# Normalising the exponentials in place on GpSimd, and transposing them plainly on TensorE

## The chip, the cores and the metric

One core of one Trainium2 chip runs the whole kernel. The metric is the device time of one execution in microseconds (us), shown as the median over runs. Engines are called by their names or by the profile's short ones: TensorE (PE, its weight loads PEld), VectorE (DVE), ScalarE (ACT), GpSimd (POOL), SyncE (SP).

## The reference, cut to what matters

The kernel computes one adaLN transformer layer on two batches of 512 tokens of width 256, in fp32: modulated layer norm, attention with 16 heads of width 16, and a mixture of 8 experts. The change lies in the attention, of which this is the core:

```python
logits = jnp.einsum('bnth,bnsh->bnts', q, k)
logits = _cross_head_proj(logits, pre_qw1, pre_qw2, pre_kw1, pre_kw2, pre_qdd, pre_kdd)
logits = jnp.where(mask, logits, jnp.finfo(jnp.float32).min)
probs = jax.nn.softmax(logits, axis=-1)
probs = _cross_head_proj(probs, post_qw1, post_qw2, post_kw1, post_kw2, post_qdd, post_kdd)
o = jnp.einsum('bnts,bnsh->bnth', probs, v)

def _cross_head_proj(inputs, qw1, qw2, kw1, kw2, qdd, kdd):
    h_q = jnp.einsum('bnts,btin->btsi', inputs, qw1)
    out = inputs + jnp.einsum('btsi,btin->bnts', h_q, qw2)
    h_k = jnp.einsum('bnts,bsin->btsi', inputs, kw1)
    out = out + jnp.einsum('btsi,bsin->bnts', h_k, kw2)
    ...
```

So the probabilities of every head are needed three times after the softmax: in sums over heads with weights of the query (h_q), in sums over heads with weights of the key (h_k), and in the product with the values. The softmax divides each row (one query of one head) by its sum.

## The kernel before, in words

For each of the two batches the attention runs over 8 pairs of heads (q) and, within a pair, over 4 tiles of 128 queries (t). One such step is called u, 32 to a batch, with t = u % 4 and q = u // 4; j is the head within the pair. Because of the causal mask tile t holds P * (t + 1) = 128 to 512 columns of keys, kept in the triangular tile `XH`. Each engine has an order of its own, written out by hand, and semaphores tie them together:

- TensorE at u: `logits(u)` (L1221, L1229; L1229 multiplies by the diagonals `DG` that GpSimd makes), `transposes(u-5)` (L1241), `values(u-6)` (L1254), after every second pair `own_transposes` (L1262).
- ScalarE at u: `products(u+1)` (L639, L641), `transposed(u-5)`, which copies the transposed tile out of PSUM (L661), `exponentials(u)`, in place in `XH`, with row sums in `rowsum` (L652).
- VectorE at u: `sums_inverted(u-1)`, the reciprocal `rsum` of the row sums (L901), `logits(u)`, which reads the logits out of PSUM and takes the row minimum (L891), `key_sums(u-5)` (L924), `query_sums(u-1)` (L912), and after every second pair `own_outputs` (L933, L934).
- GpSimd at u: `sum_weights(u-1)` (L471, L474), `diagonals(q+1, t)` for the next pair (L463; none in the last pair), `masked_terms(u+1)` (L482), and at the end of a batch `value_factors` (L490).

Nothing divides by the row sum directly. `sum_weights` folds the reciprocal in twice. L471 multiplies the two query weights of each head by `rsum` into the small tile `w1r`, which `query_sums` uses as the scalar of its multiply-add. L474 spreads `rsum` over the identity into two diagonal matrices, 128x256 elements in `RD_T`, and `transposes` multiplies each 128x128 block of exponentials by such a diagonal, which transposes it and scales it in one product.

`transposes(u)` with s = u % 4 handles key tile s of the pair, that is the blocks of query tiles t = s to 3, so 4 - s blocks for each head: 20 blocks for a pair, 320 in all. `key_sums` reads the transposed tile from PSUM (4 - s blocks wide) and adds to `Hk` in SBUF. `query_sums` reads `XH` (t + 1 blocks wide) and `Hp`, both in SBUF, and adds to `Hp`. Each of the two issues four instructions a step.

Before the attention, L1170 transposes tiles plainly on TensorE, L448 and L453 are copies on GpSimd, and L415 fills a tile. L1208 seeds the PSUM banks with the mask.

## Time and profile before

| what | value |
| --- | --- |
| time, median of 3 runs (lowest to highest) | 676.83 us (674.4 to 677.9) |
| the profiled execution's own time | 674.0 us |
| its span, first to last instruction | 672.2 us |
| busy share of the span: PE, DVE, ACT, POOL | 88%, 73%, 50%, 33% |
| mean granted TensorE clock | 0.949 |

Between the span and the profiled execution's own time lie 1.8 us. A matmul's end is modelled in the profile and consecutive matmuls overlap, so the busy share of TensorE says less than the distances between starts. A granted clock of 1.00 is 2.4 GHz. In a timeline a row is a run of like instructions: start, length of the whole run, engine, line, operation, output<-input, shape, count, and in brackets the idle time before it with what ended it.

### The profile page before, as it was taken

The page shows a single profiled execution, that of the slowest core. Times are in us where ns is not written, and L with a number is a line of the kernel's source. Part 1 is how long each engine was busy: PE and PEld are TensorE (multiplying, and loading weights), DVE is VectorE, ACT ScalarE, POOL GpSimd, SP SyncE. Part 2 cuts the span into 40 slices and gives each one's busy share as a digit, 9 for nine tenths or more (in the row PEclk, how much of TensorE's full clock was granted, in tenths as well). Part 3 has the DMA queues.
Part 4 walks back from the last instruction along what each step waited for, and adds up shares of the span by engine and source line. Part 5 has one row for each costly group of instructions (what it writes and reads, how often), then busy time and mean ns, then how long its engine had stood idle before and what let it go on. Part 6 is the DMA issues. An engine that isn't in the chain of part 4 may idle for free.

```text
span 672.2 us, 11500 instructions
## 1 busy us (share of the span) xinstructions
PE 590.7 (88%) x3660; PEld 443.2 (66%) x3660; DVE 490.0 (73%) x1269; ACT 339.1 (50%) x879; POOL 221.5 (33%) x418
## 2 busy tenths in 40 slices
PE   3999998899999998786988999999997785979990
PEld 1887667787777776465857877777876564646650
DVE  5444973889999999665757899999998547644434
ACT  2445628777678774210638678677772212223320
POOL 1000435544454444001535445444532002341104
PEclk9999998899999999899899999999997997789995
DMA  8200010000000000000023010000000420022214
GB/s 299 80 2 0 1 32 0 17 17 17 17 2 17 17 2 1 1 0 1 17 77 97 11 54 18 17 17 18 1 2 1 164 73 0 16 87 71 70 48 133
DMA packets 20475, 25.45 MB, mean 38 GB/s; under 512 B 3296, under 2 KB 16352, under 8 KB 20416
## 3 DMA queue, kind: packets, MB, share of 16 engines
q1 hardware_dynamic: 18928, 20.66, 10.0%
q0 software_dynamic: 1488, 4.07, 2.0%
q8 instruction: 30, 0.49, 0.3%
q14 instruction: 29, 0.24, 0.1%
HBM read 14.49 MB, written 6.03 MB: 31 GB/s over the span
## 4 chain that ended last, share of the span: by engine, by line
PE 70%; DVE 9%; ACT 8%; issue 5%; POOL 3%; DMA 2%; SPq 1%; POOLq 0%; DVEq 0%; ACTq 0%
PE bank L1229 20%; PE bank L1241 10%; PE bank L1221 6%; PE bank L1388 4%; PE bank L1254 3%; PE bank L1299 3%; PE bank L1304 3%; PE bank L1192 3%; PE bank L1181 2%; PE bank L1113 2%; PE bank L1404 2%; PE bank L1170 2%; PE bank L1122 2%; ACT bank L639 2%; ACT big L652 1%
## 5 line engine op out<-in xcount | busy, mean ns | idle before, releaser
L1229 PEld LDWEIGHTS bank<-DG,HK 128*128 128x128 f32 x1280 | 151.5, 196 | 28.4 <-issue 22.7
L1229 PE MATMUL bank<-DG,HK 128*128 128x128 f32 x1280 | 163.9, 284 | 0.0
L924 DVE SCALAR_TENSOR_TENSOR late<-bank,W,late 128x512 f32<-128x512 f32 (+3 forms) x256 | 129.0, 546 | 14.3 <-ACT PT L661 3.8
L463 POOL TENSOR_TENSOR DG<-ident,W 128x512 f32<-128x512 f32 x64 | 71.9, 1127 | 8.2 <-DVE big L834 8.2
L639 ACT ACTIVATE bank<-HQ,W 128x128 f32<-128x128 f32 (+3 forms) x128 | 61.8, 513 | 19.1 <-PE bank L1208 19.1
L471 POOL TENSOR_TENSOR w1r<-W,rsum 128x4 f32<-128x4 f32 x64 | 13.0, 203 | 169.5 <-DVE rsum L901 169.5
L912 DVE SCALAR_TENSOR_TENSOR early<-big,w1r,early 128x128 f32<-128x128 f32 (+3 forms) x128 | 66.2, 558 | 1.1
L661 ACT ACTIVATE PT<-bank 128x512 f32<-128x512 f32 (+1 forms) x64 | 31.1, 486 | 70.9 <-PE bank L1241 70.7
L1221 PE MATMUL bank<-KCg,QCg 32*128 32x128 f32 (+3 forms) x256 | 52.1, 481 | 11.2 <-ACT Y L641 7.7
L448 POOL COPY late<-big 128x256 f32<-128x256 f32 x8 | 4.7, 590 | 121.9 <-issue 62.5
L1221 PEld LDWEIGHTS bank<-KCg,QCg 32*128 32x128 f32 x256 | 19.8, 183 | 36.8 <-issue 36.1
L652 ACT ACTIVATE big<-big,rowmin 128x128 f32<-128x128 f32 (+3 forms) x64 | 35.3, 553 | 9.0 <-DVE rowmin L891 8.4
L1042 DVE SCALAR_TENSOR_TENSOR Y<-Y,bank 128x256 f32<-128x256 f32 x23 | 9.7, 420 | 38.5 <-ACT Y L713 38.5
L912 DVE SCALAR_TENSOR_TENSOR early<-X,w1r,early 128x128 f32<-128x128 f32 (+3 forms) x64 | 35.0, 588 | 0.0
L912 DVE SCALAR_TENSOR_TENSOR early<-late,w1r,early 128x128 f32<-128x128 f32 (+3 forms) x64 | 32.5, 550 | 1.1
L718 ACT ACTIVATE hT<-bank 128x256 f32<-128x256 f32 x23 | 8.8, 384 | 41.3 <-PE bank L1395 41.3
L661 ACT ACTIVATE big<-bank 128x384 f32<-128x384 f32 (+1 forms) x64 | 22.2, 373 | 14.7 <-PE bank L1241 13.8
L687 ACT ACTIVATE hT<-bank 128x256 f32<-128x256 f32 x8 | 3.1, 384 | 52.2 <-PE bank L1310 52.2
L641 ACT ACTIVATE X<-HQ,W 128x128 f32<-128x128 f32 (+1 forms) x64 | 28.5, 493 | 0.0
L953 DVE TENSOR_TENSOR ou<-bank,W 128x256 f32<-128x256 f32 x16 | 6.0, 420 | 30.8 <-PE bank L1304 30.8
L1388 PE MATMUL bank<-big,O 128*128 x60 | 28.2, 593 | 0.0
L1254 PE MATMUL bank<-PT,VK 128*32 128x512 f32 (+1 forms) x128 | 27.7, 512 | 0.0
(230 smaller groups left out, 1274.4 us busy)
## 6 DMA issues: line engine op xcount, KB each, us to landing
QCg<-QC SPq DMA_DIRECT2D x16, 128.0 KB, 2.2
KCg<-KC SPq DMA_DIRECT2D x16, 128.0 KB, 2.3
big<-in_gate_w SPq DMA_DIRECT2D x8, 256.0 KB, 3.8
big<-in_up_w SPq DMA_DIRECT2D x8, 256.0 KB, 3.9
big<-in_down_w SPq DMA_DIRECT2D x8, 256.0 KB, 4.7
slots_in<-late SPq DMA_DIRECT2D x1, 1920.0 KB, 11.4
DG<-slots_in POOLq DMA_DIRECT2D x15, 128.0 KB, 2.3
slots_out<-PT SPq DMA_DIRECT2D x15, 128.0 KB, 1.7
```

The source lines that it names most:

```text
L463: pool.tensor_tensor(DG[:, q % 2, s, :, :, :], bc(bc(ident[:, :], 1, 2), 1, R), bc(w2, 3, P), ALU.mult).then_inc(pair_ready, 1)
L639: act.activation(bank[u % 2 * 2 + j][:, 0:P * (t + 1)], HQ[:, 0, TRI[t]:TRI[t + 1]], ACT.Copy, scale=weight(b * TI + t, 0, 2, 2 * q + j))
L641: ins = act.activation(ZT[u % 2][j][:, 0:P * (t + 1)], HQ[:, 1, TRI[t]:TRI[t + 1]], ACT.Copy, scale=weight(b * TI + t, 0, 3, 2 * q + j))
L652: act.activation(x, x, ACT.Exp, bias=rowmin[:, t, j:j + 1], scale=-1.0, accum_out=rowsum[:, t, j:j + 1]).then_inc(exp_done, 1)
L661: act.activation(PTS[u % 2][j][:, 0:P * (TI - s)], bank[4 + j][:, 0:P * (TI - s)], ACT.Copy).then_inc(pt_ready, 1)
L912: ins = dve.scalar_tensor_tensor(hp, XH[q % 2][j][:, TRI[t]:TRI[t + 1]], w1r[:, t, r, j:j + 1], hp, ALU.mult, ALU.add)
L924: ins = dve.scalar_tensor_tensor(hk, bank[4 + j][:, 0:P * (TI - s)], weight(b * TI + s, 3, r, 2 * q + j), hk, ALU.mult, ALU.add)
L1221: pe.matmul(bank[u % 2 * 2 + j][:, 0:P * (t + 1)], QCg[row:row + 32, P * t:P * (t + 1)], KCg[row:row + 32, 0:P * (t + 1)], start=False, st ...
L1229: mm = pe.matmul(bk[:, s * P:(s + 1) * P], HK[:, r, off:off + P], DG[:, p, s, r, j, :], start=False, stop=(s == t and r == R - 1), skip_gr ...
L1241: mm = pe.matmul(bank[4 + j][:, (t - s) * P:(t - s + 1) * P], XH[q % 2][j][:, TRI[t] + s * P:TRI[t] + (s + 1) * P], RD_T[q % 2][t][:, j, : ...
L1254: mm = pe.matmul(bank[6 + g % 2][col:col + 32, P * s:T], VK[:, s, 2 * q + j, :, :].rearrange("p u h -> p (u h)"), PTS[u % 2][j][:, 0:P * ( ...
L1388: mm = pe.matmul(bank[n % 2][:, :], src[:, c, :], w[:, c, :], start=(c == 0), stop=(c == KT - 1))
```

## The change

The two tiles `w1r` and `RD_T` go, and with them both instructions of `sum_weights`. In their place GpSimd multiplies the exponentials of each head in `XH` by the reciprocal of the row sum, in place: two instructions a step, 128 to 512 columns wide. `query_sums` then takes its scalar from `W` directly, and `transposes` becomes a plain transpose with the identity. The semaphore `normal_ready` counts two a step, and TensorE and VectorE wait on it head by head.

```diff
-                def sum_weights(u):
+                def normalised(u):
                     t, q = at(u)
                     U = b * STEPS + u
                     pool.wait_ge(rsum_ready, U + 1)
-                    after(pool, hp_added, 2 * (U - TI) + 2)
-                    pool.tensor_tensor(w1r[:, t, :, :], weights_of(b * TI + t)[:, 2, 0:2, 2 * q:2 * q + 2],
-                                       bc(rsum[:, t, :], 1, R), ALU.mult).then_inc(w1r_ready, 1)
-                    after(pool, pt_mm, 2 * (U - 2 * TI) + 2)
-                    pool.tensor_tensor(RD_T[q % 2][t], bc(ident[:, :], 1, 2), bc(rsum[:, t, :], 2, P), ALU.mult).then_inc(rd_ready, 1)
+                    for j in range(2):
+                        x, i = XH[q % 2][j][:, TRI[t]:TRI[t + 1]], j
+                        pool.tensor_scalar(x, x, rsum[:, t, i:i + 1], None, ALU.mult).then_inc(normal_ready, 1)
...
                 def query_sums(u):
-                    dve.wait_ge(w1r_ready, U + 1)
                     for j in range(2):
+                        dve.wait_ge(normal_ready, 2 * U + j + 1)
                         after(dve, hp_added, 2 * U + j)
                         for r in range(R):
                             hp = Hp[:, r, TRI[t]:TRI[t + 1]]
-                            ins = dve.scalar_tensor_tensor(hp, XH[q % 2][j][:, TRI[t]:TRI[t + 1]], w1r[:, t, r, j:j + 1], hp, ALU.mult, ALU.add)
+                            ins = dve.scalar_tensor_tensor(hp, XH[q % 2][j][:, TRI[t]:TRI[t + 1]], weight(b * TI + t, 2, r, 2 * q + j), hp, ALU.mult, ALU.add)
...
                 def transposes(u):
-                    pe.wait_ge(rd_ready, U - s + TI)
                     for j in range(2):
+                        pe.wait_ge(normal_ready, 2 * (U - s + TI - 1) + j + 1)
                         after(pe, hk_added, 2 * (U - 1) + j + 1)
                         after(pe, pt_ready, 2 * (U - 1) + j + 1)
                         for t in range(s, TI):
-                            mm = pe.matmul(bank[4 + j][:, (t - s) * P:(t - s + 1) * P], XH[q % 2][j][:, TRI[t] + s * P:TRI[t] + (s + 1) * P],
-                                           RD_T[q % 2][t][:, j, :], start=True, stop=True)
+                            mm = pe.transpose(bank[4 + j][:, (t - s) * P:(t - s + 1) * P], XH[q % 2][j][:, TRI[t] + s * P:TRI[t] + (s + 1) * P], ident[:, :])
                         mm.then_inc(pt_mm, 1)
```

In `sums_inverted` the wait that protects `rsum` counts `normal_ready` instead of `rd_ready`. Nothing else changes.

## Rows read from the trace of the kernel before

**Rows 1.** The chain that ended last, 183.9 to 204.3 us, one pair of heads: start, length, what
```profile
186.65 1.79 PE bank L1241 x16
...
192.50 1.52 PE bank L1241 x12
...
199.83 0.46 PE bank L1241 x4
```

**Rows 2.** Busy time by engine in stretches: PE, PEld, DVE, ACT, POOL (instructions), clock, DMA, GB/s
```profile
121.18:143.55 22.37, 21.58 (x152) 17.31 (x152) 19.56 (x49) 15.32 (x41) 10.51 (x20) 0.92 0.06 15
143.55:266.39 122.84, 119.61 (x912) 92.88 (x908) 117.78 (x319) 88.49 (x235) 57.48 (x120) 1.00 0.04 10
388.66:511.23 122.57, 119.34 (x910) 92.80 (x908) 118.00 (x319) 88.57 (x235) 57.92 (x120) 1.00 0.05 14
```

**Rows 3.** Timeline of VectorE, from one reciprocal to the next
```profile
194.12 0.16 DVE L901 RECIPROCAL rsum<-rowsum 128x2 f32<-128x2 f32 x1
...
199.15 0.16 DVE L901 RECIPROCAL rsum<-rowsum 128x2 f32<-128x2 f32 x1
...
200.05 0.69 DVE L891 CUSTOM_DVE_ANT_0 late<-bank,Y 128x512 f32<-128x512 f32 x1 [0.15 <-PE bank L1229]
...
204.80 0.16 DVE L901 RECIPROCAL rsum<-rowsum 128x2 f32<-128x2 f32 x1
...
209.42 0.16 DVE L901 RECIPROCAL rsum<-rowsum 128x2 f32<-128x2 f32 x1
...
214.18 0.16 DVE L901 RECIPROCAL rsum<-rowsum 128x2 f32<-128x2 f32 x1
...
220.00 0.15 DVE L901 RECIPROCAL rsum<-rowsum 128x2 f32<-128x2 f32 x1
```

**Rows 4.** Two lines of TensorE: count, least/median/largest ns, first and last start
```profile
L1170 PE MATMUL bank<-ident,late x160: 272/273/475, 73.3 to 332.0; 128*128 128x128 f32 x160
L1241 PE MATMUL bank<-RD,X x160: 274/275/421, 125.8 to 508.4; 128*128 128x128 f32 x160
```

**Rows 5.** Timeline of TensorE: plain transposes ahead of the attention
```profile
73.33 4.18 PE L1170 MATMUL bank<-ident,late 128*128 128x128 f32 x36 [0.73 <-ACT mod L550]
```

**Rows 6.** Three lines of GpSimd: count, least/median/largest ns
```profile
L453 POOL COPY late<-big x8: 601/804/806, 68.3 to 328.4; 128x512 f32<-128x512 f32 x8
...
L463 POOL TENSOR_TENSOR DG<-ident,W x64: 1042/1044/3246, 86.7 to 485.7; 128x512 f32<-128x512 f32 x64
...
L482 POOL TENSOR_SCALAR_AFFINE_SELECT X<-X x64: 292/295/349, 103.4 to 496.2; 128x128 f32<-128x128 f32 x64
```

**Rows 7.** Timeline around 205 us: GpSimd and VectorE in the step of the widest query sums
```profile
205.04 0.20 POOL L471 TENSOR_TENSOR w1r<-W,rsum 128x4 f32<-128x4 f32 x1 [3.39 <-DVE rsum L901]
205.20 0.61 POOL L474 TENSOR_TENSOR RD<-ident,rsum 128x256 f32<-128x256 f32 x1
...
205.77 1.05 POOL L463 TENSOR_TENSOR DG<-ident,W 128x512 f32<-128x512 f32 x1
...
206.52 1.54 DVE L912 SCALAR_TENSOR_TENSOR early<-X,w1r,early 128x512 f32<-128x512 f32 x2
...
208.09 1.42 DVE L912 SCALAR_TENSOR_TENSOR early<-late,w1r,early 128x512 f32<-128x512 f32 x2
```

**Rows 8.** Timeline around 122 us: the same step in the first pair of a batch
```profile
121.66 2.53 DVE L912 SCALAR_TENSOR_TENSOR early<-X,w1r,early 128x512 f32<-128x512 f32 x2
```

**Rows 9.** Timeline of VectorE: waits while a batch starts and ends
```profile
127.48 2.93 DVE L924 SCALAR_TENSOR_TENSOR late<-bank,W,late 128x512 f32<-128x512 f32 x4 [0.91 <-ACT PT L661]
...
138.79 0.69 DVE L891 CUSTOM_DVE_ANT_0 big<-bank,Y 128x512 f32<-128x512 f32 x1 [1.09 <-PE bank L1229]
...
274.60 1.14 DVE L924 SCALAR_TENSOR_TENSOR late<-bank,W,late 128x384 f32<-128x384 f32 x2 [0.76 <-ACT big L661]
```

**Rows 10.** Stretches with the granted clock (third figure from the right), columns as in rows 2
```profile
73.00:78.00 5.00, 4.45 (x38) 4.16 (x39) 5.00 (x13) 4.18 (x11) 3.31 (x5) 1.00 0.01 3
...
120.00:124.00 4.00, 2.39 (x12) 2.09 (x13) 3.96 (x10) 3.84 (x12) 2.58 (x4) 0.79 0.30 70
```

More of the change, by code:

```diff
@@ L163, in adaln_layer @@
         rsum = sb("rsum", [P, TI, 2])
-        w1r = sb("w1r", [P, TI, R, 2])
         ou = sb("ou", [P, 2, D])
         c_rows = [Y[:, i // 2, D + P * (i % 2):D + P * (i % 2) + P] for i in range(KT * B)]
-        RD = sb("RD", [P, 2 * TI, P])
-        RD_T = [[RD[:, 2 * t:2 * t + 2, :] for t in range(TI)],
-                [a.rearrange("p (j c) -> p j c", j=2) for a in (
-                    Y[:, 1, 0:2 * P], Y[:, 1, 2 * P:4 * P], late4[:, R * TRK[TI] + TRI[TI]:],
-                    qkw_s[:, :, :].rearrange("p c m -> p (c m)"))]]
         h = Y[:, :, 0:D]
@@ L242, in adaln_layer @@
         pair_ready, vw_ready = sem("pair_ready"), sem("vw_ready")
-        own_T, own_mm, own_read, sums_clear, seedable, rsum_ready, w1r_ready, rd_ready, hk_added = (
-            sem(n) for n in ("own_T", "own_mm", "own_read", "sums_clear", "seedable", "rsum_ready", "w1r_ready", "rd_ready", "hk_added"))
+        own_T, own_mm, own_read, sums_clear, seedable, rsum_ready, normal_ready, hk_added = (
+            sem(n) for n in ("own_T", "own_mm", "own_read", "sums_clear", "seedable", "rsum_ready", "normal_ready", "hk_added"))
         logit_mm, logit_read, prod_ready, masked_ready = sem("logit_mm"), sem("logit_read"), sem("prod_ready"), sem("masked_ready")
@@ L499, in _ @@
                     if u >= 1:
-                        sum_weights(u - 1)
+                        normalised(u - 1)
                     if q + 1 < PAIRS:
@@ L899, in sums_inverted @@
                     dve.wait_ge(exp_done, 2 * U + 2)
-                    after(dve, rd_ready, U - TI + 1)
+                    after(dve, normal_ready, 2 * (U - TI) + 2)
                     dve.reciprocal(rsum[:, t, :], rowsum[:, t, :]).then_inc(rsum_ready, 1)
```

## The prediction

> **What bounds the kernel now.** I read the chain of waits first. It follows TensorE: in one pair of heads [rows 1] the transposing products (L1241) are on it three times, 1.79, 1.52 and 0.46 us. That invites the reading that every microsecond taken from them is won. So I next read the busy time by engine in the pair stage [rows 2]: over 122.84 us TensorE is busy 119.61 and VectorE 117.78, so both are nearly full. To see what VectorE could do at best I read its timeline from one reciprocal (L901) to the next [rows 3]. The four steps of a pair take 4.62 us (204.80 to 209.42), 4.76, 5.03 (194.12 to 199.15) and 5.65, the last with a wait of 0.15. Without it a pair costs VectorE 19.91 us. Own outputs, after every second pair, add 0.79 (214.18 to 220.00 against 5.03). Six pairs with three own outputs make 6 x 19.91 + 3 x 0.79 = 121.83 us, where the two stretches took 122.84 and 122.57 [rows 2]. **VectorE is the second bound, 1.0 and 0.7 us behind the first, in 123 us.** Whatever TensorE gives back there, no more is to be had.
>
> **What TensorE loses in work.** A product with a diagonal leaves two records of MATMUL: the line reads 80 blocks of `X` (4 pairs x 10 blocks x 2 batches) and shows 160 records; L1170 transposes 160 blocks plainly and shows 160 [rows 4]. The distance between records is the same: (4.18 - 0.27) / 35 = 0.112 us plain [rows 5], 1.79 / 16 = 0.112 for the products [rows 1]. A plain transpose so saves 0.112 us of TensorE: 320 x 0.112 = 36 us in all, 2.2 us a pair. Of it about 1.7 is on the chain in each pair, and the bound above cuts it to 1.7 us for both steady stretches together.
>
> **Where a batch starts and ends VectorE does wait for TensorE.** The first full pair takes 22.37 us [rows 2], with waits of 0.91 for the first transposed tile and 1.09 for logits late behind transposes [rows 9]. After: its first step, 4.41 us now, gets 0.6 longer (below), the others run near their dense lengths, 4.76 + 5.03 + 5.50, with some 0.2 for logits still just late: 5.05 + 15.3 + 0.2 = 20.55, a gain of 1.8 a batch. At the end of a batch transposes, copies and key sums run one behind the other, with VectorE idle 0.76 at 274.60 [rows 9] and three shorter times. Halving the blocks of two to three products takes about 1.3 from that; the last query sums give 0.3 back to GpSimd. I take 1.0 a batch. The same for both batches: -3.6 and -2.0.
>
> **What GpSimd gains and loses.** Out go L471 (0.20 us) and L474 (0.61) [rows 7], in come two multiplications of 128 to 512 columns. The trace has no such operation. Nearest in kind, one input and one output from SBUF, are the copy of 512 columns, at best 0.60 us, and the select of 128 columns, 0.295 [rows 6]: 0.295 + 0.80 ns a column, so 0.30, 0.40, 0.50 and 0.60 us. For 512 columns the bound above is L463 with its two inputs, 1.04; the bound below is the 0.80 ns a column with no fixed part, 0.41. I take 0.60, the row nearest in operands. GpSimd, 57.5 busy of 122.8 us [rows 2], has room for it. The Trainium skill, page "GPSIMD Engine Reference", section 3.1, gives a body of up to two operations 1.03 cycles an element at 1.2 GHz; from that page I estimate 0.44 us for 512 elements plus a fixed part that by the select would be 0.19, thus 0.63 where the row says 0.60, and the sum would be 0.6 us less favourable.
>
> In three of four steps nothing waits for this. The tightest is the one of 5.65 us: its query sums are its last four instructions, 384 columns wide, at the rate of the widest (1.42 for two of 512 [rows 7]) 2.1 us, so they start near +3.5 behind the reciprocal, and GpSimd, from its multiplications to both selects, is done at 0.24 + 2 x 0.50 + 1.04 + 0.55 = +2.8. **In the fourth, widest queries and narrowest keys, it does.** There the reciprocal starts at 204.80, GpSimd at +0.24, the diagonals of the next pair (L463) at +0.97 and end at +2.02, and the query sums (L912) start at +1.72 [rows 3, 7]. Both read SBUF, L912 two operands. It costs something: the first pair of L912 takes 1.54 against 1.42 for the next, 0.12 for an overlap of 0.30 [rows 7]. Where the diagonals arrive with L912 under way it takes 2.53, 1.1 more [rows 8]. Now the multiplications push the diagonals back: two at 0.60, each overlapping the next by 0.04 as 0.20 + 0.61 gives 0.73 [rows 7], is 1.14 instead of 0.73. The diagonals end at +2.43, the overlap is 0.71, the stall 0.53, so 0.41 more on VectorE, which is the bound. This happens in five pairs a batch (q = 1 to 5; the first is in the start above, the last two have no diagonals): 10 x 0.41 = +4.1.
>
> **Waits.** TensorE's new wait on `normal_ready` is for a step finished about two steps earlier, so the logits queued behind it lose nothing; only at a batch's end is it the last step, and there the first head is ready at +0.84, where the diagonals were at +1.0. VectorE's wait, head by head, has own outputs and the next reciprocal queued behind it; in the widest step the first head is ready at +0.84 and the second at +1.40, before the +1.72. Only in the first pair of a batch, without key sums between, does L912 wait (+0.84 against +0.48), then meet the second multiplication: 0.36 + 0.3, the 0.6 above. `query_sums` reading `W` instead of `w1r` changes no shape and costs nothing. No DMA moves.
>
> **The sum.** -3.6 - 1.7 - 2.0 + 4.1 = -3.2 us against the profiled execution's 674.0, its span being 672.2 and 1.8 around it: 670.8. That execution lies 2.8 below the median of 676.83. I carry the difference over to the median: **673.6 us**. No change can be told within about 0.5%, 3.4 us.
>
> **Rivals.**
> *The diagonals do not hold VectorE more than now.* If a multiplication nears its bound of 0.41 (two then take 0.74, as the 0.73 now), or L463's late part is harmless, the 4.1 falls away: -7.3, 669.5 us. For it: the stall now is less than the overlap. Against it: the 2.53 of [rows 8]. Chance 0.22.
> *GpSimd takes the bound in the widest step (slower).* From 0.78 us a multiplication (0.24 + 2 x 0.74 = 1.72) the diagonals arrive behind the start of L912 and cost what they cost in [rows 8]: 1.1 instead of 0.12, +10 for ten steps, -7.3 + 10 = +2.7, 679.5 us. At 1.04 L912 also waits for the second multiplication, 0.4 more in each, and in starts and ends: about +8, 685 us. Break-even lies at 0.73 more a step, just below that point. For it: the copy took 0.80 in the median, and a scalar operand may cost what a second input does. I price it at 681. Chance 0.25.
> *TensorE's clock falls.* With gaps in TensorE's work once a pair the granted clock may drop to 1.2 GHz as after the idle time near 120 us, where it was 0.79 in 4 us [rows 10]. What a fall costs: the first full pair has a clock of 0.92 [rows 2], so 2 x 0.08 x 22.4 = 3.6 us at the low level, 1.8 us of TensorE's work. Its new slack in a pair, about 2 us (1.7 from the chain, 0.3 from the longer pair), covers one fall; a second would not fit: +1.7 for each of 12 steady pairs, +20 on -3.2, some 694 us. Against it: 36 plain transposes in a row, among other work, ran at a granted 1.00 [rows 5, 10]. The Trainium skill, page "TensorE: Matmul & The Clock Gate", Part 4, says that a transpose does not count as busy the way a matmul does and keeps the clock low; by that rule this case would be the likely one, and the trace so far disagrees. Chance 0.06.
> *The change does not do what it says,* a transpose costing two records after all. Only costs are left: steady stretches of 121.83 + 5 x 0.41 = 123.9 against 122.7, and 0.6 at each start, +3.6 in all, 680.4 us. Against it: [rows 4]. Chance 0.02.
>
> **How the numbers follow.** The forecast has 0.45. Taken for 0.52 to 0.68 us a multiplication it makes 672 to 675, so about 0.18 of it is faster by over 0.5% and 0.27 within. The first rival adds 0.22 to faster; the second 0.09 within and 0.16 slower; the clock 0.06 and the last 0.02 slower. That is 0.40 faster, 0.36 same, 0.24 slower. The range 668 to 681 holds the forecast, the first rival and the lower half of the second; its upper half and the clock, below 0.2 together, lie outside.
>
> **What would show it.** L1241 with 320 records at 0.112 apart, some 36 us less busy TensorE. L912 never idle but longer for 512 columns, with L463 beginning at +1.4 behind the reciprocal. Steady pairs of 20.3 and 21.1 us by the reciprocals, longer than 19.91, although TensorE idles 2 us a pair, the chain now following VectorE. A first full pair of 20.6 instead of 22.37. The multiplication's own duration decides most: at 0.60 the forecast, over 0.78 the slower rival. Wrong would be: steady pairs clearly below 19.9, or a granted clock under 0.95 in the stretch that now has 1.00.

## The result and the profile after

Before and after, measured beside each other, take 677.37 and **698.26 us** (four runs each, 696.82 to 701.46 after); the ratio is **1.0334, with 95% interval 1.0307 to 1.0361**. The change makes the kernel 3.3% slower. I had forecast 673.6 us and a range of 668 to 681. A run more than 1.5% above the fastest of its kernel counts as slow and stays out of the ratios given below; that befell two of the four of x3_tensor_tensor, its profiled one among them.

The profiled execution after takes 697.77 us, its span is 696.0. First the page's busy time by engine, and the chain that ended last, by engine and by line:

```profile
PE 574.8 (83%) x3340; PEld 408.6 (59%) x3340; DVE 508.8 (73%) x1269; ACT 336.9 (48%) x879; POOL 321.3 (46%) x418
...
PE 37%; POOL 26%; issue 22%; DVE 9%; DMA 2%; ACT 1%; SPq 1%; POOLq 0%; DVEq 0%; ACTq 0%
POOL DG L457 8%; POOL big L466 5%; POOL late L466 5%; PE bank L1379 4%; PE bank L1221 3%; POOL X L474 3%; PE bank L1290 3%; PE bank L1295 2%; PE bank L1184 2%; PE bank L1173 2%; PE bank L1105 2%; PE bank L1395 2%; PE bank L1162 2%; PE bank L1114 2%; PE bank L1233 2%
```

The same line of the chain, by engine, before:

```profile
PE 70%; DVE 9%; ACT 8%; issue 5%; POOL 3%; DMA 2%; SPq 1%; POOLq 0%; DVEq 0%; ACTq 0%
```

GpSimd, 221.5 us busy before, is at 321.3, and more than a quarter of the chain is now its own. VectorE, to whose work the change adds nothing, has 508.8 us instead of 490.0. The line numbers have moved: L466 is the new multiplication, L457 the diagonals (L463 before), L474 the selects, L904 the query sums (L912), L893 the reciprocal, L1233 the transposes (L1241).

The stretches that answer to [rows 2], cut at the same reciprocals, columns as there:

```profile
123.51:145.12 21.61, 20.52 (x139) 15.46 (x138) 19.57 (x49) 14.85 (x40) 16.33 (x20) 0.92 0.06 13
145.12:277.72 132.60, 112.44 (x783) 79.54 (x782) 125.83 (x320) 87.55 (x235) 95.17 (x120) 0.97 0.04 9
...
400.63:533.26 132.63, 112.92 (x782) 79.51 (x780) 125.82 (x320) 87.52 (x235) 95.17 (x120) 0.96 0.04 11
```

Six pairs take 132.60 us, where they took 122.84. TensorE has become idle in them (112.44 of 132.60), and VectorE is busy 125.83, the same instructions 8.05 us longer. The two stretches together are 19.8 us longer, of 23.8 in the whole span. So most of the loss is there, and it is in VectorE's instructions more than in its waits: over the first stretch its idle time grows from 5.1 to 6.8 us, and its waits of nameable cause sum to 1.4. Which instructions? The query sums: the groups of L912 sum to 133.8 us before, those of L904 to 153.5. Split by width, four times the mean of one is 1.39, 1.92, 2.45 and 3.26 us before (128 to 512 columns), and 1.40, 2.00, 2.88 and 3.95 after. Nearly all of it is in the two wide steps.

What GpSimd's multiplication costs, from the groups of L466 with shapes apart (count, then busy us, mean ns of one, idle before):

```profile
L466 POOL TENSOR_SCALAR big<-big,rsum 128x512 f32<-128x512 f32 x16 | 24.8, 1563 | 11.3 <-DVE rsum L893 11.3
...
L466 POOL TENSOR_SCALAR big<-big,rsum 128x384 f32<-128x384 f32 x16 | 19.7, 1243 | 19.4 <-DVE rsum L893 19.4
...
L466 POOL TENSOR_SCALAR big<-big,rsum 128x256 f32<-128x256 f32 x16 | 14.6, 923 | 16.8 <-DVE rsum L893 16.8
...
L466 POOL TENSOR_SCALAR big<-big,rsum 128x128 f32<-128x128 f32 x16 | 9.4, 602 | 2.9 <-DVE rsum L893 2.8
```

It is 1.56 us at 512 columns, where I took 0.60 and bounded by 1.04. The slope is (1563 - 602) / 384 = 2.50 ns a column. And the timeline around the two wide steps of one pair, GpSimd and VectorE, beside [rows 7]:

```profile
183.56 2.46 POOL L466 TENSOR_SCALAR big<-big,rsum 128x384 f32<-128x384 f32 x2 [2.62 <-DVE rsum L893]
...
185.98 1.04 POOL L457 TENSOR_TENSOR DG<-ident,W 128x512 f32<-128x512 f32 x1
...
186.35 2.90 DVE L904 SCALAR_TENSOR_TENSOR early<-big,W,early 128x384 f32<-128x384 f32 x4
...
186.98 1.17 POOL L474 TENSOR_SCALAR_AFFINE_SELECT X<-X 128x128 f32<-128x128 f32 x2
...
189.17 0.16 DVE L893 RECIPROCAL rsum<-rowsum 128x2 f32<-128x2 f32 x1
...
189.43 3.10 POOL L466 TENSOR_SCALAR big<-big,rsum 128x512 f32<-128x512 f32 x2 [1.28 <-DVE rsum L893]
...
191.03 3.98 DVE L904 SCALAR_TENSOR_TENSOR early<-big,W,early 128x512 f32<-128x512 f32 x4
...
192.50 1.26 POOL L457 TENSOR_TENSOR DG<-ident,W 128x512 f32<-128x512 f32 x1
...
193.72 0.74 POOL L474 TENSOR_SCALAR_AFFINE_SELECT hT<-hT 128x128 f32<-128x128 f32 x1
...
194.42 0.73 POOL L474 TENSOR_SCALAR_AFFINE_SELECT Y<-Y 128x128 f32<-128x128 f32 x1
```

The query sums of 384 columns before, one head behind the other:

```profile
202.57 1.14 DVE L912 SCALAR_TENSOR_TENSOR early<-X,w1r,early 128x384 f32<-128x384 f32 x2
...
203.74 1.15 DVE L912 SCALAR_TENSOR_TENSOR early<-late,w1r,early 128x384 f32<-128x384 f32 x2
```

In the widest step GpSimd is at it from 189.43 without a pause: two multiplications, then the diagonals, then two selects. The query sums begin at 191.03 and lie beside it from their first to their last instruction: 3.98 us, where [rows 7] has 1.54 + 1.42 = 2.96. In the step before, which I had taken at nothing, the multiplications have pushed diagonals and selects under the query sums as well: 2.90 for four of 384 columns instead of about 2.3. That is 1.0 and 0.6 us a pair, 1.6 together. A pair takes 21.61 us from reciprocal to reciprocal: 1.5 more than the 20.13 of most pairs before, in which TensorE was the bound, and 1.7 more than VectorE's dense 19.91.

The transposes, as a line (count, least/median/largest ns):

```profile
L1233 PE MATMUL bank<-ident,big x160: 272/273/477, 147.0 to 547.7; 128*128 128x128 f32 x160
L1233 PE MATMUL bank<-ident,X x80: 272/273/421, 127.2 to 529.7; 128*128 128x128 f32 x80
L1233 PE MATMUL bank<-ident,late x80: 272/273/447, 127.9 to 530.7; 128*128 128x128 f32 x80
```

They are 320 records, half of before, as expected; but TensorE's busy time falls only from 590.7 to 574.8 us, 16 and not 36. Its granted clock is lower: 1.00 in both steady stretches before, 0.97 and 0.96 here, and 0.66 and 0.59 in the 20 us behind the last reciprocal of each batch, where before had 0.91 and 0.74.

### The profile page after: what moved, and what is told of

Its sections match the earlier page's. It is cut to its first block, busy times and chain, and to the rows that moved or that the text cites. A ratio compares the mean times of both kernels' runs of the same rounds, so it can differ in the third digit from the quotient of the medians.

```text
span 696.0 us, 10864 instructions
## 1 busy us (share of the span) xinstructions
PE 574.8 (83%) x3340; PEld 408.6 (59%) x3340; DVE 508.8 (73%) x1269; ACT 336.9 (48%) x879; POOL 321.3 (46%) x418
## 3 DMA queue, kind: packets, MB, share of 16 engines
q1 hardware_dynamic: 18928, 20.66, 9.7%
q0 software_dynamic: 1488, 4.07, 1.9%
## 4 chain that ended last, share of the span: by engine, by line
PE 37%; POOL 26%; issue 22%; DVE 9%; DMA 2%; ACT 1%; SPq 1%; POOLq 0%; DVEq 0%; ACTq 0%
POOL DG L457 8%; POOL big L466 5%; POOL late L466 5%; PE bank L1379 4%; PE bank L1221 3%; POOL X L474 3%; PE bank L1290 3%; PE bank L1295 2%; PE bank L1184 2%; PE bank L1173 2%; PE bank L1105 2%; PE bank L1395 2%; PE bank L1162 2%; PE bank L1114 2%; PE bank L1233 2%
## 5 line engine op out<-in xcount | busy, mean ns | idle before, releaser
L466 POOL TENSOR_SCALAR big<-big,rsum 128x128 f32<-128x128 f32 (+3 forms) x64 | 68.5, 1083 | 50.4 <-DVE rsum L893 50.3
L904 DVE SCALAR_TENSOR_TENSOR early<-big,W,early 128x128 f32<-128x128 f32 (+3 forms) x128 | 77.6, 646 | 4.6 <-POOL big L466 0.9
L457 POOL TENSOR_TENSOR DG<-ident,W 128x512 f32<-128x512 f32 x64 | 73.5, 1153 | 8.2 <-DVE big L826 8.2
L1233 PE MATMUL bank<-ident,big 128*128 128x128 f32 x160 | 33.1, 324 | 29.2 <-POOL big L466 18.0
L466 POOL TENSOR_SCALAR X<-X,rsum 128x128 f32<-128x128 f32 (+3 forms) x32 | 34.6, 1083 | 44.4 <-DVE rsum L893 44.3
L1233 PEld LDWEIGHTS bank<-ident,big 128*128 128x128 f32 x160 | 20.8, 161 | 43.9 <-POOL big L466 22.8
L904 DVE SCALAR_TENSOR_TENSOR early<-X,W,early 128x128 f32<-128x128 f32 (+3 forms) x64 | 39.6, 657 | 3.0 <-POOL X L466 2.6
L1213 PEld LDWEIGHTS bank<-KCg,QCg 32*128 32x128 f32 x256 | 20.1, 186 | 35.7 <-issue 35.2
L904 DVE SCALAR_TENSOR_TENSOR early<-late,W,early 128x128 f32<-128x128 f32 (+3 forms) x64 | 36.4, 609 | 3.4
L474 POOL TENSOR_SCALAR_AFFINE_SELECT X<-X 128x128 f32<-128x128 f32 x64 | 25.0, 410 | 21.0 <-ACT X L633 21.0
L466 POOL TENSOR_SCALAR late<-late,rsum 128x128 f32<-128x128 f32 (+3 forms) x32 | 34.6, 1083 | 0.0
L644 ACT ACTIVATE X<-X,rowmin 128x128 f32<-128x128 f32 (+3 forms) x32 | 17.9, 560 | 26.6 <-DVE rowmin L883 26.5
```

Of the source, the lines that this page charges most:

```text
L457: pool.tensor_tensor(DG[:, q % 2, s, :, :, :], bc(bc(ident[:, :], 1, 2), 1, R), bc(w2, 3, P), ALU.mult).then_inc(pair_ready, 1)
L466: pool.tensor_scalar(x, x, rsum[:, t, i:i + 1], None, ALU.mult).then_inc(normal_ready, 1)
L474: pool.affine_select(out=z, in_=z, compare_op=ALU.is_ge, fill=MASKED, base=0, pattern=[[-1, P]], channel_multiplier=1).then_inc(masked_rea ...
L644: act.activation(x, x, ACT.Exp, bias=rowmin[:, t, j:j + 1], scale=-1.0, accum_out=rowsum[:, t, j:j + 1]).then_inc(exp_done, 1)
L904: ins = dve.scalar_tensor_tensor(hp, XH[q % 2][j][:, TRI[t]:TRI[t + 1]], weight(b * TI + t, 2, r, 2 * q + j), hp, ALU.mult, ALU.add)
L1213: pe.matmul(bank[u % 2 * 2 + j][:, 0:P * (t + 1)], QCg[row:row + 32, P * t:P * (t + 1)], KCg[row:row + 32, 0:P * (t + 1)], start=False, st ...
```

## The experiments

Every profile is cut at the same reciprocals as [rows 2]. Read from VectorE's timeline, in us: up to the fourth reciprocal of the first batch; first full pair; six pairs; from there to the fourth reciprocal of the second batch; its first full pair; its six pairs; the rest of the span.

| kernel | start | first full pair | six pairs | between | first full pair | six pairs | rest | span |
|---|---|---|---|---|---|---|---|---|
| before | 121.18 | 22.37 | 122.84 | 99.90 | 22.37 | 122.57 | 160.97 | 672.2 |
| the change | 123.51 | 21.61 | 132.60 | 101.30 | 21.61 | 132.63 | 162.74 | 696.0 |
| x1_no_division | 123.08 | 19.90 | 121.76 | 103.73 | 19.90 | 121.54 | 162.19 | 672.1 |
| x2_scratch_scalar | 122.50 | 20.84 | 141.40 | 103.50 | 20.84 | 135.88 | 160.04 | 705.0 |
| x3_tensor_tensor | 124.77 | 21.18 | 140.54 | 100.60 | 21.17 | 137.77 | 161.47 | 707.5 |
| x4_scalar_engine | 123.16 | 19.84 | 124.10 | 107.33 | 19.63 | 122.30 | 165.14 | 681.5 |
| y1_immediate | 124.67 | 21.22 | 129.31 | 104.81 | 21.19 | 129.31 | 166.49 | 697.0 |
| y2_no_division_products | 123.01 | 21.59 | 123.13 | 103.59 | 20.06 | 122.58 | 160.64 | 674.6 |
| y3_change_products | 123.05 | 21.61 | 131.59 | 103.49 | 22.06 | 131.58 | 162.62 | 696.0 |
| y4_diagonals_first | 123.75 | 22.14 | 134.00 | 104.15 | 22.13 | 135.28 | 161.65 | 703.1 |
| z1_copy | 122.78 | 20.65 | 124.00 | 101.49 | 20.66 | 123.96 | 165.46 | 679.0 |
| z2_widest_alone | 122.40 | 21.06 | 128.06 | 100.64 | 21.02 | 128.04 | 161.28 | 682.5 |
| z3_all_but_widest | 123.45 | 19.94 | 124.91 | 101.50 | 20.41 | 124.89 | 161.30 | 676.4 |
| w1_copy_products | 122.98 | 22.37 | 124.86 | 99.12 | 22.37 | 124.91 | 162.59 | 679.2 |

The profiled execution of before is a short one: in all others the start is 1.2 to 3.6 us longer, whatever they change. Half or more of that lies ahead of the first reciprocal, in work that no edit touches; I take it for no effect of an edit.

### The division taken out altogether

**x1_no_division**: the change without `normalised`; what waited for it waits for the exponentials.

```
-                    if u >= 1:
-                        normalised(u - 1)
...
-                    after(dve, normal_ready, 2 * (U - TI) + 2)
...
-                        dve.wait_ge(normal_ready, 2 * U + j + 1)
...
-                        pe.wait_ge(normal_ready, 2 * (U - s + TI - 1) + j + 1)
+                        pe.wait_ge(exp_done, 2 * (U - s + TI - 1) + j + 1)
```

> Leaves out the division by the row sums altogether: GpSimd has neither the two instructions of before nor the multiplications, TensorE transposes plainly, query sums take their weight from W. It shows what the plain transposes alone are worth. Theory 'VectorE is the second bound': pairs fall to the dense 19.9 us (with own outputs 20.7) and the starts and ends of the batches give their part, 669 us, a ratio of 0.985 to 0.992. Rival 'TensorE was the bound': 1.8 us a pair on top, about 650 us, 0.96. Rival 'the clock falls with plain transposes': granted clock below 0.93 in the pair stage and a time above 676.

675.72 us, ratio 0.9999 (0.9979 to 1.0019). **Nothing is won even where the division costs nothing.** The steady stretches are 0.1 and 0.3 us below the 121.83 that I had called VectorE's least, and a first full pair takes 19.90 instead of 22.37, so the kernel does run as expected from the second pair to the last of each batch. That wins 7.0 us against the profile before, and as much is lost outside: 3.8 us between the batches, 1.2 in the rest, 1.9 in the start. The clock rival may be part of it. Here are the first 20 us after the last reciprocal of each batch, columns as in rows 2:

```profile
264.74:284.74 20.00, 14.28 (x58) 8.15 (x59) 12.83 (x28) 5.34 (x13) 0.00 (x0) 0.60 0.00 1
509.91:529.91 20.00, 14.32 (x53) 7.69 (x54) 12.84 (x28) 5.34 (x13) 0.00 (x0) 0.50 0.11 31
```

Before, the granted clock there is 0.91 and 0.74.

**y2_no_division_products**: x1 with the transposes as products with the identity, so TensorE has its 36 us back (by the distances between starts; in busy time 24, from 569.0 to 593.0).

```
-                            mm = pe.transpose(bank[4 + j][...], XH[q % 2][j][...], ident[:, :])
+                            mm = pe.matmul(bank[4 + j][...], XH[q % 2][j][...], ident[:, :], start=True, stop=True)
```

> x1_no_division (no division anywhere) with the transposes made by two-pass products with the identity, in two records, as before; the division by the sums is left out here too. Theory that in x1 TensorE's clock took back at the ends of the batches what the plain transposes gave: the stretch 262 to 290 us is back at a granted clock of 0.9 or more (0.70 in x1), from the last reciprocal of the first batch to the first of the second at most 86 us (87.3 in x1), steady pairs 19.9 to 20.1, time 668 to 673. Rival, that the ends have another cause: clock 0.7 there again and time 675 to 677. Rival, that TensorE bounds the steady pairs then: pairs 20.3 or more, time over 677.

676.77 us, 0.9991 (0.9973 to 1.001). The clock is back at the ends (0.83 and 0.91 in the same 20 us), and the time is not: my expectation missed. The rest is 1.55 us shorter than in x1, but the pairs are as long as before (20.1 us from one reciprocal to the next: TensorE's bound), and 3.7 us between the batches stay. Of them 2.4 are in the second batch's first pair, 20.61 us instead of 18.24 (20.50 in x1), with a granted clock of 0.74 and 0.58 in 350 to 360 us, where before has 1.00: a fall at another place. So the low clock behind the last reciprocals may be one part of what x1 loses outside the pairs, the 1.55 us, and is not the whole of it. Two things follow all the same: GpSimd's former work for the division (L471, L474) cost no time, and x1 and y2, 36 us of TensorE's work apart, cannot be told apart in time.

### GpSimd's multiplication with nobody waiting, and in other forms

**x2_scratch_scalar**: x1 with the same multiplications done by GpSimd on a spare tile.

```
...
+                    for j in range(2):
+                        after(pool, normal_ready, 2 * U + j - 2)
+                        pool.tensor_scalar(scr[:, (2 * U + j) % 3, 0:P * (t + 1)], woT_s[...], rsum[:, t, j:j + 1], None, ALU.mult).then_inc(normal_ready, 1)
...
```

> As x1_no_division (no division in the result), but GpSimd issues the multiplications of the changed kernel, same widths, same place, same wait for the reciprocal, on a spare tile that nobody waits for. Theory 'beside': the loss comes from GpSimd instructions lying beside the query sums, which read two operands from SBUF; then L904 is as long as in the changed kernel (about 19 us more than before in sum) and the time is 690 to 698 us. Rival 'waits': the loss comes from TensorE and VectorE waiting for normalised heads; then the time is near x1_no_division, 669 to 675 us. A mixture shows as the part in between.

706.06 us, 1.0441 (1.0375 to 1.0506): the time is lost though no head waits for a multiplication. The rival of the waits, with its 669 to 675 us, falls. But my expectation missed too, on the other side: VectorE's query sums are 138.7 us in sum, hardly more than in x1 (139.0). Here it is GpSimd that is held up, from its timeline and VectorE's:

```profile
167.83 4.21 POOL L468 TENSOR_SCALAR scr<-woT_s,rsum 128x512 f32<-128x512 f32 x2 [4.34 <-DVE rsum L895]
...
169.29 1.40 DVE L905 SCALAR_TENSOR_TENSOR early<-X,W,early 128x512 f32<-128x512 f32 x2
...
170.73 1.64 DVE L905 SCALAR_TENSOR_TENSOR early<-late,W,early 128x512 f32<-128x512 f32 x2
...
173.23 0.29 POOL L476 TENSOR_SCALAR_AFFINE_SELECT hT<-hT 128x128 f32<-128x128 f32 x1
...
173.69 0.42 DVE L885 CUSTOM_DVE_ANT_0 big<-bank,hT 128x256 f32<-128x256 f32 x1 [1.24 <-issue]
```

Two multiplications take 4.21 us instead of 3.1, and the first query sums keep their 1.40. The diagonals and the selects queue behind the multiplications, and VectorE's logits wait for the select of the tile that they add: they start at 173.69, 0.17 us after that select ends, and 1.24 us after the engine fell idle. That wait stands in pairs of full clock as well: two of the second batch, at a granted 1.00, take 21.74 us with VectorE busy 19.94. So GpSimd holds VectorE up by another path than a head. On top comes TensorE's clock, 0.90 and 0.94 in the steady stretches: single pairs take 23.2 to 24.6 us, and over six pairs VectorE is busy 120.11 of 141.40 us. Why the other engine loses here than in the change was not settled.

**x3_tensor_tensor**: the change with the multiplication as a product of two tensors, the second the reciprocal spread over the columns.

```
-                        pool.tensor_scalar(x, x, rsum[:, t, i:i + 1], None, ALU.mult)
+                        pool.tensor_tensor(x, x, rsum[:, t, i:i + 1].broadcast_to([P, P * (t + 1)]), ALU.mult)
```

> As the changed kernel, but the multiplication is a product of two tensors with the reciprocal spread over the row, which for 512 columns should take 1.04 us like the diagonals instead of 1.56. Theory 'the duration of the multiplication decides': L904 loses less and the time falls to 680 to 688 us, ratio 1.005 to 1.017; in the widest step the first query sum still meets the second multiplication. Rival 'it is reading SBUF twice that hurts' (two inputs on GpSimd beside two on VectorE): no better than the changed kernel, 695 or more.

The four runs take 696.76 to 709.34 us; the two shorter ones give the ratio, 1.0366 (1.0294 to 1.0439). My expectation of 680 to 688 us missed. The profile is of a run of 709.23 us. The multiplication is shorter, 399/612/826/1039 ns by width, as my bound of 1.04 had it, and its 384 columns no longer hurt: 2.46 us for four query sums. In the widest step they take 4.17, for the diagonals now arrive with the query sums under way:

```profile
171.68 2.56 DVE L904 SCALAR_TENSOR_TENSOR early<-X,W,early 128x512 f32<-128x512 f32 x2
...
172.20 1.49 POOL L457 TENSOR_TENSOR DG<-ident,W 128x512 f32<-128x512 f32 x1
```

2.56 is the 2.53 of [rows 8]. A pair with no clock fall takes 21.17 us, 0.44 less than in the change; but the steady stretches of this profile have a granted clock of 0.89 and 0.91 and single pairs of 24. The mean clock of the whole span is 0.898 in it, and 0.904 and 0.915 in the two shorter runs, of which no profile was kept. So these runs do not say that 1.04 us a multiplication costs 3.7%; what brings the clock down more often here stays open.

**y1_immediate**: the change multiplying by a constant, so that the division by the sums is left out.

```
-                        pool.tensor_scalar(x, x, rsum[:, t, i:i + 1], None, ALU.mult)
+                        pool.tensor_scalar(x, x, 1.0, None, ALU.mult)
```

> The change with one edit: GpSimd multiplies by the constant 1.0 instead of by the row's reciprocal sum (so the division by the sums is left out); every wait, tile and order stays. It puts the kernel in the world of the prediction, where a multiplication of 512 columns was to take 0.60 us. Theory that the length of the multiplication decides and that the number read per partition makes it long: 512 columns take under 0.9 us instead of 1.56, the query sums together under 145 us instead of 153.6, steady pairs about 20.3 instead of 21.6, time 674 to 684. Rival, that GpSimd takes three cycles a column whatever it multiplies by: 1.56 us, query sums 153 to 154, time 696 to 700. Rival, that the plain transposes and the clock cost the time and not GpSimd: short multiplications but over 690.

700.13 us, 1.0351 (1.0321 to 1.0381). 528, 848, 1168 and 1488 ns: the number read per partition costs 75 ns and the 2.50 ns a column stay. It is the operation that is slow, as the rival said. The query sums (149.9 us in sum) and the six pairs (129.31) are a little shorter, and the time between the batches (3.5 us longer) and the rest (3.8) take it back.

**z1_copy**: the change with a copy in place of the multiplication (the division is left out again), which gives GpSimd just the durations that I had predicted with.

```
-                        pool.tensor_scalar(x, x, rsum[:, t, i:i + 1], None, ALU.mult)
+                        pool.tensor_copy(x, x)
```

> The change with GpSimd copying each head's exponentials onto themselves instead of multiplying them (the division by the sums is left out); every wait, tile and order stays. The one copy of 512 columns by GpSimd in the trace takes 0.74 us, so this is the world of the prediction (0.60 us, slower from 0.78 us). Theory that the length of GpSimd's work beside the query sums decides: 512 columns in 0.5 to 0.8 us, four query sums of 512 columns in 3.2 to 3.5 us instead of 3.95, query sums together 137 to 143 us, steady pairs 20.1 to 20.6, time 676 to 683. Rival, that GpSimd at work in the same tile costs VectorE as much however short it is: four query sums 3.8 us or more, pairs 21.1 or more, time over 690. Rival, that the copy takes three cycles a column too (1.4 us or more): 696 to 700.

681.64 us, 1.0105 (1.0076 to 1.0133): two thirds of the loss are gone. The groups of the copy, and VectorE beside GpSimd in the widest step:

```profile
L466 POOL COPY big<-big 128x512 f32<-128x512 f32 x16 | 9.3, 614 | 24.6 <-DVE rsum L893 24.6
...
L466 POOL COPY big<-big 128x384 f32<-128x384 f32 x16 | 7.6, 507 | 27.2 <-DVE rsum L893 27.2
...
L466 POOL COPY big<-big 128x128 f32<-128x128 f32 x16 | 4.2, 294 | 14.5 <-DVE rsum L893 14.5
```

```profile
205.57 0.61 POOL L466 COPY X<-X 128x512 f32<-128x512 f32 x1 [2.89 <-DVE rsum L893]
...
206.12 0.62 POOL L466 COPY late<-late 128x512 f32<-128x512 f32 x1
...
206.70 1.05 POOL L457 TENSOR_TENSOR DG<-ident,W 128x512 f32<-128x512 f32 x1
...
207.06 1.92 DVE L904 SCALAR_TENSOR_TENSOR early<-X,W,early 128x512 f32<-128x512 f32 x2
...
209.09 1.41 DVE L904 SCALAR_TENSOR_TENSOR early<-late,W,early 128x512 f32<-128x512 f32 x2
```

The diagonals overlap the query sums by 0.69 us (207.06 to 207.75), and that costs 1.92 - 1.41 = 0.51. I had predicted 0.71 and 0.53. The world of the prediction exists; it is just not the world of this multiplication.

**z2_widest_alone** and **z3_all_but_widest**: the change's multiplications in the step of 512 columns alone, and in the three others (there with `t < TI - 1`).

```
+                    if not (t == TI - 1):
+                        pool.sem_inc(normal_ready, 2)
+                        return
```

> The change with the multiplications made only in the step of 512 columns; in the steps of 128, 256 and 384 columns GpSimd only counts the semaphore up (there the division by the sums is left out). Theory that the loss is the stretch of the query sums beside the multiplications of the wide steps: four query sums of 512 columns again 3.9 to 4.0 us, those of 384 columns 2.4 to 2.6, steady pairs 20.7 to 21.0, time 686 to 690, some two thirds of the loss. Rival, that the loss is what the heads wait for in all steps alike: pairs 20.3, time 680 to 683. Rival, that GpSimd as a whole bounds the pair and any relief frees it: pairs 19.9 to 20.1, time 675 to 678.

> The other part of the change's multiplications: those of 128, 256 and 384 columns are made, that of 512 is left out (there the division by the sums is left out). Theory of the wide steps: four query sums of 384 columns 2.8 to 2.9 us as in the change, those of 512 columns 3.1 to 3.3, steady pairs 20.3 to 20.6, time 680 to 685, and the losses of this run and of z2_widest_alone add up to about the change's 21 us. Rival, that the wait for the heads in all steps carries it: pairs 21 or more, time 689 or more. My prediction took this part at nothing: then 674 to 677.

687.31 us, 1.0178 (1.016 to 1.0196), and 678.84 us, 1.0061 (1.0028 to 1.0095). Four query sums take 3.95 us at 512 columns in z2 and 2.92 at 384 in z3; where the multiplication is left out they are 2.45 at 384 in z2 and 3.08 at 512 in z3. Each step pays for its own multiplication. I had expected 680 to 685 us for z3, and losses that add up to the change's 21 us; neither came. In the time, 1.8 + 0.6 is less than 3.3. The bound accounts for it in part, as each part first uses up the slack between VectorE and TensorE: against VectorE's own best, x1's 121.76, the six pairs are 6.3 longer in z2, 3.2 in z3 and 9.8 in y3 below, so there the two parts nearly add up.

**y4_diagonals_first**: the change with the diagonals made ahead of GpSimd's wait for the reciprocals.

```
-                    if u >= 1:
-                        normalised(u - 1)
                     if q + 1 < PAIRS:
                         diagonals(q + 1, t)
+                    if u >= 1:
+                        normalised(u - 1)
```

> The change with one order changed on GpSimd: the diagonals of the next pair are made before the wait for the reciprocals and not after the multiplications, so that they lie in its idle 2.3 us and beside VectorE's key sums, which read PSUM. Theory that what GpSimd does beside the query sums stretches them, the diagonals as well as the multiplications: the query sums at 512 columns take 3.4 to 3.7 us for four instead of 3.98, in sum 143 to 149 us instead of 153.6, steady pairs 20.9 to 21.3, time 687 to 693. Rival, that only the multiplications stretch them, whatever lies behind: 153 us and 697 to 699. Rival, that the diagonals push the multiplications past the reciprocals: over 700.

704.89 us, 1.0433 (1.0391 to 1.0475), slower than the change, and most pairs take 22.1 us instead of 21.6. The query sums are 159.4 us in sum instead of fewer. My edit did not do what I meant: the diagonals wait for nothing, so they run right behind the selects and not in the idle time ahead of the next reciprocal. They have only become the last thing that GpSimd does in a step, and lie wholly beside the query sums. From its timeline and VectorE's:

```profile
171.84 2.29 DVE L904 SCALAR_TENSOR_TENSOR early<-late,W,early 128x512 f32<-128x512 f32 x2
...
172.12 1.47 POOL L457 TENSOR_TENSOR DG<-ident,W 128x512 f32<-128x512 f32 x1
```

2.29 us for two query sums, where two beside a multiplication take 1.83 and two alone 1.42. Both engines lose: the diagonals take 1.47 instead of 1.04. That agrees with the theory that the diagonals count too, though the run was no test of less of them.

### TensorE's share

**y3_change_products**: the change with the edit of y2.

> The change with its transposes as products of the normalised exponentials with the identity (two records, 36 us more for TensorE), nothing else. Theory that VectorE, stretched by GpSimd, bounds the steady pairs and the clock takes some us at the ends: steady pairs still 21.6, the clock of the batch ends (280 to 290 us 0.50 in the change) above 0.8, time 691 to 696. Rival, that TensorE is as near to the bound as VectorE: 700 or more. Rival, that the clock is worth nothing: 697 to 699.

697.03 us, 1.0305 (1.0269 to 1.0342), not the 691 to 696 that I expected but the 697 to 699 of the rival "the clock is worth nothing". Giving TensorE 36 us of work back costs nothing. Six pairs of y3, and below it one stretch of the change:

```profile
144.66:276.25 131.59, 123.36 (x908) 93.87 (x907) 126.02 (x320) 88.16 (x235) 95.80 (x120) 1.00 0.04 9
```

```profile
190.00:200.00 10.00, 8.16 (x39) 6.04 (x39) 9.53 (x22) 7.14 (x18) 7.84 (x10) 0.66 0.00 1
```

With the products the clock stays at its upper level (2.4 GHz) for all six pairs, at the same pace of VectorE. With plain transposes it falls to the lower one (1.2 GHz) once a batch and makes one pair 22.6 instead of 21.6. That is the whole effect in the steady pairs, 1.0 us a batch. The ends do not follow here: in the 20 us behind the last reciprocals the clock is 0.81 and 0.74 instead of 0.66 and 0.59, but the time between the batches is 2.2 us longer and the rest the same.

**w1_copy_products**: z1 with the edit of y2.

> z1_copy (GpSimd copies instead of multiplying, division left out) with the transposes as two-pass products with the identity, so 36 us more work for TensorE. In z1_copy the time from the last reciprocal to the end of the span was 165.5 us against 161.0 before, with a granted clock of 0.52 and 0.50 in its first 20 us against 0.51 and 0.98. Theory that the plain transposes leave TensorE less to do while a batch drains, its granted clock stays at the lower level there, and that takes back what they gave: the clock of the second 10 us after the last reciprocal is above 0.85, this tail 160 to 162.5 us, and in spite of more work the time is 676 to 679.5, at or below the 681.6 of z1_copy. Rival, that the tail has another cause: 165 again, and 682 or more. Rival, that TensorE becomes the bound of the steady pairs beside the copies: pairs over 20.8 and 684 or more.

681.89 us, 1.0079 (1.0052 to 1.0107): the same time as z1, and inside the two are opposites. The 20 us after each last reciprocal, first of z1, then of w1:

```profile
267.43:287.43 20.00, 12.84 (x55) 7.25 (x56) 13.37 (x28) 4.99 (x13) 3.32 (x4) 0.69 0.00 1
513.54:533.54 20.00, 13.75 (x52) 7.17 (x53) 13.37 (x28) 5.15 (x13) 3.32 (x4) 0.51 0.09 24
```

```profile
270.21:290.21 20.00, 14.34 (x84) 9.90 (x84) 14.04 (x30) 5.09 (x13) 3.31 (x4) 0.91 0.00 1
516.61:536.61 20.00, 14.66 (x73) 10.13 (x74) 13.37 (x28) 5.32 (x13) 3.32 (x4) 0.78 0.10 29
```

By the table the plain transposes win 1.7 us in each first full pair and 0.9 in each six pairs, 5.2 together. They lose 2.4 between the batches and 2.9 in the rest, 5.2 as well, with the granted clock at 0.69 and 0.51 where the products have 0.91 and 0.78. It reaches past the attention. The same 16 products of z1, of w1 and of x1, 40 us behind the last reciprocal:

```profile
554.51 5.38 PE L1290 MATMUL bank<-VK,X 128*128 128x256 f32 x16 [0.57 <-DVE xs L959]
```

```profile
556.58 3.69 PE L1290 MATMUL bank<-VK,X 128*128 128x256 f32 x16 [0.57 <-DVE xs L959]
```

```profile
550.28 3.69 PE L1286 MATMUL bank<-VK,X 128*128 128x256 f32 x16 [0.57 <-DVE xs L955]
```

The tail of 162.6 us and the clock of the second 10 us, 0.84 in the second batch, lie just beside what I expected (at most 162.5, above 0.85). The expected time of 676 to 679.5 did not come: I had not counted what the pairs would lose.

### Another engine for the multiplication

**x4_scalar_engine**: ScalarE multiplies, between its copies of the transposes and its next exponentials.

```
...
+                        act.activation(x, x, ACT.Copy, scale=rsum[:, t, j:j + 1]).then_inc(normal_ready, 1)
...
```

> ScalarE makes the multiplications, between its copies of transposed tiles and its exponentials, and GpSimd only diagonals and selects. Theory 'GpSimd beside the query sums costs the time': L904 returns to 134 us in sum and the time to 668 to 675 us, ratio 0.985 to 0.997, unless ScalarE becomes the bound: it is busy 88 of 123 us in the steady pairs and gets 4.4 us a pair more, 26 us in six, so 115 of 123. Rival 'ScalarE is in the loop that sets the pace': each step then gets the multiplication on its path between reading the logits and the next products, 1 to 2 us a pair, 690 us or more.

681.69 us, 1.0082 (1.0045 to 1.0119), where I had expected 668 to 675. ScalarE takes 0.72 us for 512 columns, and VectorE's query sums are hardly stretched (135.5 us in sum, 133.8 before). In the second batch six pairs take 122.30, the best but x1. It is the ends that cost, 7.4 us between the batches and 4.2 in the rest:

```profile
267.10:287.10 20.00, 14.30 (x53) 7.63 (x54) 12.83 (x28) 6.68 (x15) 0.00 (x0) 0.50 0.00 1
516.36:536.36 20.00, 14.29 (x53) 7.62 (x54) 12.84 (x28) 6.67 (x15) 0.00 (x0) 0.50 0.10 28
```

Of this way of dividing it is the best found, and no faster than the kernel before. x1, which does not divide at all and still takes 0.9999 of it, says that none is likely to be.

## Why the prediction was wrong, step by step

**The bound.** Right. x1 takes 121.76 and 121.54 us for the six pairs, where I had worked out 121.83 as VectorE's least and said that no more was to be had. All that TensorE gave back beyond it bought nothing.

**TensorE's work.** Right in records and in distance: four transposes take 0.60 us in the change, (0.60 - 0.27) / 3 = 0.11 apart. The 36 us of busy time became 16. One part is the lower clock: with products y3 is busy 599.4, 24.6 more than the change. The other is that distances overstate busy time: in the first six pairs, at 1.00 in both, z1 and w1 are busy 109.30 and 120.51, 11.2 apart, where 120 x 0.112 makes 13.4.

**The start of a batch.** I predicted 20.55 us for the first full pair; with the predicted durations (z1) it takes 20.65 and 20.66. In the change itself it is 21.61.

**The multiplication's duration: the step that failed.** "I take 0.60, the row nearest in operands." The term +4.1 rests on it. It is 1.56 us at 512 columns, outside the bounds of 0.41 to 1.04. The nearest rows were a copy and a select, and the copy does take 0.61 in z1; a multiplication by a number is no copy to GpSimd. From z1 to the change, all else the same, the ratio goes from 1.0105 to 1.0334: **2.3 of the 3.3%**, some 15 us. In the steady stretches, where the sum had -1.7 + 4.1 = 2.4 us, the change is 19.8 longer than before. The page "GPSIMD Engine Reference" of the Trainium skill, section 3.1, by whose 1.03 cycles an element I had estimated 0.63 us, agrees with the copy and not with the multiplication: 2.50 ns a column are 3.0 cycles at its 1.2 GHz. The same section gives about 2.6 cycles for two tensor inputs, where x3 shows (1039 - 399) / 384 = 1.67 ns, 2.0 cycles.

**Only the widest step pays.** Wrong with it. I had GpSimd done at +2.8 in the step of 384 columns; it is done at about +4.8 (188.15 against the reciprocal at 183.30), and that step pays 0.6 us a pair. z3 shows it alone.

**What an overlap costs.** Right: in z1 0.51 us for 0.69 of overlap against 0.53 for 0.71, and the two steady stretches are 2.55 us longer than before where -1.7 + 4.1 makes 2.4. It was the size of the overlap that was off. (Two multiplications at 0.60, less the overlaps, make 1.12 and not 1.14: 0.2 us in the sum.)

**The ends of the batches: the second step that failed.** I predicted -1.0 us each. In z1 they are +1.6 and +4.5, against a profile of before that is a short one. The forecast would then have missed with the right duration too: z1, with GpSimd's work as long as predicted, takes 681.64 us where 673.6 was forecast, outside the range by 0.6. Between z1 and w1 the kind of transpose is the only difference, and the ends are 5.2 us apart, with the clock. Between x1 and y2 they are 1.7 apart in the same sense, between the change and y3 2.1 in the other. So the clock at the ends goes with a cost in one pair of kernels, read from one execution of each; where its falls land, and why not alike in all, stays open. What holds in all three pairs is the sum: 36 us of TensorE's work made no difference in time beyond their intervals (0.9999 and 0.9991, 1.0105 and 1.0079, 1.0334 and 1.0305).

**The rivals.** The slower one, "GpSimd takes the bound in the widest step", had the place and the mechanism. Its threshold of 0.78 us lies between z1's 0.61 and x3's 1.04, and no run tried it. I priced it at 681 because I did not believe in more than 1.04. The clock rival, at 0.06, was thought of in the steady pairs, for 20 us. In the change it costs 1.0 a batch there; in z1 it costs more at the ends. The Trainium skill's page "TensorE: Matmul & The Clock Gate", Part 4, says that transposes do not count as busy the way matmuls do. I wrote that the trace disagreed, from 36 transposes in a row at 1.00 [rows 5, 10]. One pair of runs fits the page better: at one pace of VectorE, products with the identity keep 1.00 through six pairs and plain transposes give 0.97 and 0.96 (y3 and the change). But the products also keep TensorE busy longer, 123.36 against 112.44 us, so the runs do not separate the two reasons, and with plain transposes the first six pairs of x1 and z1 have 1.00 as well.

## What to carry to other kernels

Before work is moved to GpSimd, measure that very operation at that width: the trace's copy stood for the multiplication, and the multiplication took 2.6 times as long. Where VectorE is the next bound and reads two operands from SBUF, each microsecond of GpSimd beside it is paid for in part. Work taken from TensorE is worth only what the next engine leaves, here 1 us in 123. Its granted clock can then be lower where it already has gaps, and in z1 against w1 that went with a loss of all that the pairs had won. And a kernel that leaves the disputed part out altogether (x1) is a cheap first question: it would have shown that there was nothing to win.

## What the runs showed of the hardware

- GpSimd, float32, in place in SBUF: multiplication by a number per partition 602/923/1243/1563 ns for 128/256/384/512 columns, by a constant 528/848/1168/1488, by a spread tensor 399/612/826/1039, a copy 294/401/507/614.
- ScalarE does the same multiplication in 400/513/614/716 ns and hardly lengthens VectorE's query sums (135.5 us in sum, 133.8 before).
- A GpSimd select of 128 columns, 0.29 to 0.30 us alone, takes 0.74 beside VectorE's query sums, in the change and before.
- When GpSimd and a VectorE instruction with two SBUF operands overlap, either may be the slower: in the change two query sums of 512 columns take 1.83 instead of 1.42 us and the multiplication keeps 1.56; in x2 the query sums keep 1.40 and two multiplications take 4.21 instead of 3.1. The Trainium skill, page "SBUF — State Buffer", describes a lock on the ports that the two engines share, held for the whole instruction. These numbers do not look like that: in the change two query sums run within 1.83 us while one multiplication of 1.56 is under way.
